# Attention and expert layer on one core: drains on GpSimd, two messages and waits moved, first chunk in halves

## The diff under test

- GpSimd drains after the scatter of each late tile but the last.
- The load of chunk 5 (the sixth) is issued at chunk 2, ahead of the rows of group 0, instead of at chunk 3.
- SyncE counts the weights of experts 0 to 3 as there before it loads those of expert 4, instead of all of them after the last load.
- VectorE's wait for the stores of the q and k parts moves from before the groups to the fifth step of group 0.
- The first chunk is loaded in two halves, with statistics and deviations for each half; its rows are normalised and transposed one by one, and ScalarE and VectorE copy one half of the transposed chunk each.

```diff
--- before.py
+++ after.py
@@ -359,6 +359,10 @@
         var_s = sem("var_s")
         rstd_s = sem("rstd_s")
         xn_s = sem("xn_s")
+        x_half_got, stats_half, var_half, rstd_half = (sem("x_half_got"), sem("stats_half"), sem("var_half"),
+                                                       sem("rstd_half"))
+        row_s = sem("row_s")
+        xt_half_sb = sem("xt_half_sb")
         xt_ready = sem("xt_ready")
         xt_sb = sem("xt_sb")
         qk_ready = sem("qk_ready")
@@ -574,7 +578,9 @@
                 src = x_rows[bass.ds(b * L + f * HALF, HALF), :].rearrange("(t p) d -> p t d", p=P)
                 sp.dma_start(x_in[:, f], src).then_inc(x_got[f], 16)
 
-            load_x(0, 0)
+            head = x_rows[0:HALF, :].rearrange("(t p) d -> p t d", p=P)
+            sp.dma_start(x_in[:, 0, 0:2], head[:, 0:2]).then_inc(x_half_got, 16)
+            sp.dma_start(x_in[:, 0, 2:TC], head[:, 2:TC]).then_inc(x_got[0], 16)
             sp.dma_start(identF[:, :], ident).then_inc(ident_in, 16)
             for i, w in enumerate((wq, wk, wv)):
                 sp.dma_start(wqkv[:, i], w.rearrange("(c p) n -> p c n", p=P)).then_inc(weights_in, 16)
@@ -608,11 +614,13 @@
 
             def chunk(b, f):
 
-                if b < B - 1:
-                    sp.wait_ge(xn_s, 2 * b + f + 1)
+                k = 2 * b + f
+                if b < B - 1 and k != 3:
+                    sp.wait_ge(xn_s, k + 1)
                     load_x(b + 1, f)
-                k = 2 * b + f
                 if k == 2:
+                    sp.wait_ge(xn_s, k + 2)
+                    load_x(b + 1, 1)
                     for g in range(2):
                         sp.wait_ge(parts_out[g], 64)
                     load_group(0, 0)
@@ -679,6 +687,9 @@
             load_weights(2)
             sp.wait_ge(st_ready, 24 * (NG - 1))
             load_weights(3)
+            for e in range(FIRST + 1):
+                sp.wait_ge(w_in[e], 32)
+                sp.sem_inc(w_ready, 1)
             sp.wait_ge(st_ready, 24 * NG)
             load_weights(4)
             sp.wait_ge(pv_s, 12 * NG)
@@ -686,7 +697,7 @@
             load_weights(6)
             sp.wait_ge(ot_ready, 2 * NG)
             load_weights(7)
-            for e in range(E):
+            for e in range(FIRST + 1, E):
                 sp.wait_ge(w_in[e], 32)
                 sp.sem_inc(w_ready, 1)
             sp.wait_ge(out_first_s, 16 * FIRST)
@@ -755,7 +766,14 @@
                 if k == CH - 3:
                     maxima_parts(0, 0)
 
-            inv_std(0, 1, stats, var_s, rstd_s)
+            pool.wait_ge(stats_half, 2)
+            pool.tensor_scalar(var[:, 0, 0:2], mv[:, 0, 0:2, 1], EPS, None, ALU.add).then_inc(var_half, 1)
+            pool.wait_ge(var_half, 1)
+            pool.tensor_tensor(rstd[:, 0, 0:2], var[:, 0, 0:2], neg_half[:, 0:2], ALU.pow).then_inc(rstd_half, 1)
+            pool.wait_ge(stats, 2)
+            pool.tensor_scalar(var[:, 0, 2:TC], mv[:, 0, 2:TC, 1], EPS, None, ALU.add).then_inc(var_s, 1)
+            pool.wait_ge(var_s, 1)
+            pool.tensor_tensor(rstd[:, 0, 2:TC], var[:, 0, 2:TC], neg_half[:, 2:TC], ALU.pow).then_inc(rstd_s, 1)
             chunks_of(chunk)
             maxima_parts(0, 1)
             pool.wait_ge(v_sb, 2 * CH)
@@ -913,6 +931,8 @@
                     out=out_rows, out_offset=bass.IndirectOffsetOnAxis(ap=ids[:, FIRST + k:FIRST + k + 1], axis=0),
                     in_=yo[:, u, D:2 * D], in_offset=None,
                     bounds_check=TOK - 1, oob_is_err=False).then_inc(out_s[u], 16)
+                if k + 1 < LATE:
+                    pool.drain()
 
 
         @block.scalar
@@ -920,6 +940,10 @@
 
             def copy_xt(k, f):
 
+                if k == 1:
+                    act.wait_ge(xt_ready, 1)
+                    act.copy(xnT[:, f, 0], ps[:, 0, :]).then_inc(xt_sb, 2)
+                    return
                 for c in range(DC):
                     act.wait_ge(xt_ready, 2 * k + c - 1)
                     act.copy(xnT[:, f, c], ps[:, c, :]).then_inc(xt_sb, 1)
@@ -1274,8 +1298,22 @@
                     if k < CH - 2:
                         row_sums(k + 2, (i,))
 
-            row_sums(0)
-            normalise(0)
+            for got, counted, rows in ((x_half_got, stats_half, (0, 1)), (x_got[0], stats, (2, 3))):
+                dve.wait_ge(got, 16)
+                for t in rows:
+                    ins = dve.bn_stats(st6[:, 0, t], x_in[:, 0, t])
+                ins.then_inc(counted, 1)
+                dve.wait_ge(counted, 1)
+                for t in rows:
+                    ins = dve.bn_aggr(mv[:, 0, t], st6[:, 0, t])
+                ins.then_inc(counted, 1)
+            for ready, rows in ((rstd_half, (0, 1)), (rstd_s, (2, 3))):
+                dve.wait_ge(ready, 1)
+                for t in rows:
+                    dve.tensor_scalar(xn[:, 0, t], x_in[:, 0, t], mv[:, 0, t, 0:1], rstd[:, 0, t:t + 1],
+                                      ALU.subtract, ALU.mult).then_inc(row_s if t < TC - 1 else xn_s, 1)
+            dve.wait_ge(xt_ready, 2)
+            dve.tensor_copy(xnT[:, 0, 1], ps[:, 1, :]).then_inc(xt_half_sb, 1)
             chunks_of(chunk)
             dve.wait_ge(max_s, 48)
             dve.tensor_tensor(mx[:, 3], mx[:, 1], mx[:, 2], ALU.max).then_inc(comb_s, 1)
@@ -1284,8 +1322,6 @@
             cent_at = E * (FC + 2 * DC)
             centT = tabT[:, cent_at:cent_at + E * DC].rearrange("p (e c) -> p c e", c=DC)
             dve.tensor_copy(centP[:, :, 0:E], centT).then_inc(cent_s, 1)
-            for f in range(2):
-                dve.wait_ge(parts_out[f], 64 * B)
 
             def residual(j, w):
 
@@ -1344,6 +1380,10 @@
             def group(n, u):
                 two, three, four = (chunk_in(n, stage) for stage in range(1, 4))
                 for s in range(NS):
+                    if n == 0 and s == 4:
+                        for f in range(2):
+                            dve.wait_ge(parts_out[f], 64 * B)
+
                     def between(h):
 
                         for out, at in (((n - 1, 1), OUT_AT[1]), ((n, 0), OUT_AT[0])):
@@ -1573,7 +1613,16 @@
                         last = transpose(ps[:, c, t * P:(t + 1) * P], xn[:, f, t, c * P:(c + 1) * P])
                     last.then_inc(xt_ready, 1)
 
-            turn(1, 0)
+            for t in range(TC):
+                if t < TC - 1:
+                    pe.wait_ge(row_s, t + 1)
+                else:
+                    pe.wait_ge(xn_s, 1)
+                for c in range(DC):
+                    last = transpose(ps[:, c, t * P:(t + 1) * P], xn[:, 0, t, c * P:(c + 1) * P])
+                    if t == TC - 1:
+                        last.then_inc(xt_ready, 1)
+            pe.wait_ge(xt_half_sb, 1)
             pe.wait_ge(weights_in, 16 * 3)
 
             in_order = ring_jobs()
```

## The program it belongs to

```python
x = x + attention(layernorm(x))        # softmax(q k^T / 4 + alibi, causal) v, then @ o_w
t = layernorm(x)                       # input of the expert layer
eid = argmax(t @ centroids.T)
alpha = sigmoid(sum(t * centroids[eid]))
xln = norm(t) * ln_g[eid] + ln_b[eid]
ffn = relu(xln @ w1[eid] + b1[eid]) @ w2[eid] + b2[eid]
out = x + (t + alpha * ffn)
```

## Baseline

| | before |
|---|---|
| median of 3 runs, us | 963.76 (959.48 to 966.95) |
| the profiled execution's own time, us | 965.63 |
| its span, us | 963.9 |
| PE busy, us | 909.5 (94%) |
| DVE busy, us | 637.5 (66%) |
| ACT busy, us | 533.1 (55%) |
| POOL busy, us | 447.9 (46%) |
| TensorE in the chain that ended last | 78% |
| VectorE in that chain | 12% |
| DMA in that chain | 2% |

### Its profile

One profiled execution on the slowest core, in us unless ns is written; L12 is line 12 of the kernel. 1 busy time (PEld: TensorE's weight loads), 2 busy tenths in 40 slices (PEclk: granted clock), 3 DMA queues, 4 the chain that ended last, 5 costly groups with the idle time before them and its releaser, 6 DMA issues.

```text
span 963.9 us, 19110 instructions
## 1 busy us (share of the span) xinstructions
PE 909.5 (94%) x6067; PEld 544.7 (57%) x6068; DVE 637.5 (66%) x2065; ACT 533.1 (55%) x913; POOL 447.9 (46%) x755
## 2 busy tenths in 40 slices
PE   5999999999999999999999999988999999999996
PEld 3645533333443343443433443455799999999995
DVE  4558778888888878888788888537544444444442
ACT  2644566676757656666566567655534444444440
POOL 3534423322238677576667675756422322322321
PEclk9999989999999999999999999999999999999999
DMA  6786754335641861663456432799311111211100
GB/s 208 189 221 164 172 68 58 43 38 68 90 55 15 134 68 38 98 68 62 79 63 82 85 37 71 244 338 276 92 47 50 50 47 45 59 46 34 49 20 1
DMA packets 68014, 88.57 MB, mean 92 GB/s; under 512 B 9899, under 2 KB 52254, under 8 KB 67746
## 3 DMA queue, kind: packets, MB, share of 16 engines
q1 hardware_dynamic: 60836, 71.36, 38.6%
q0 software_dynamic: 4992, 12.61, 4.4%
q10 hardware_dynamic: 2112, 3.68, 1.4%
HBM read 63.88 MB, written 26.10 MB: 93 GB/s over the span
## 4 chain that ended last, share of the span: by engine, by line
PE 78%; DVE 12%; POOL 3%; issue 2%; DMA 2%; SPq 1%; ACT 1%; POOLq 0%; ACTq 0%; DVEq 0%
PE ps L2037 13%; PE ps L1630 13%; PE ps L1670 13%; PE ps L2047 13%; PE ps L1651 10%; DVE ps L1217 5%; PE ps L1907 4%; PE ps L1563 4%; PE ps L1701 2%; DVE mx L1220 2%; DMA arena<-in_L_attn_x_dram 2%; PE ps L1894 2%; PE ps L1973 1%; PE ps L1956 1%; SPq L651 1%
## 5 line engine op out<-in xcount | busy, mean ns | idle before, releaser
L999 ACT ACTIVATE arena<-ps 128x1024 f32<-128x1024 f32 (+3 forms) x384 | 296.0, 813 | 115.3 <-PE ps L1651 113.4
L1217 DVE CUSTOM_DVE_ANT_0 ps<-ps,mask_home 128x512 f32<-128x512 f32 (+3 forms) x512 | 241.0, 513 | 40.6 <-PE ps L1630 36.5
L1630 PE MATMUL ps<-arena 99*128 99x512 bf16 (+3 forms) x768 | 230.5, 332 | 20.7 <-DVE mx L1217 13.4
L1630 PEld LDWEIGHTS ps<-arena 99*128 99x128 bf16 x768 | 73.4, 97 | 210.4 <-DVE mx L1217 86.7
L1651 PE MATMUL ps<-arena 102*128 102x512 bf16 (+3 forms) x768 | 189.4, 328 | 0.1
L1220 DVE TENSOR_REDUCE mx<-ps 128x1 f32<-128x512 f32 x256 | 165.6, 686 | 31.5 <-PE ps L1630 29.6
L1670 PE MATMUL ps<-arena 128*32 128x512 f32 (+3 forms) x1536 | 164.5, 500 | 0.0
L807 POOL TENSOR_SCALAR_AFFINE_SELECT arena<-arena 128x512 f32<-128x512 f32 x128 | 81.5, 637 | 154.6 <-ACT arena L999 153.6
L2037 PEld LDWEIGHTS ps<-arena 128*128 128x128 f32 x1152 | 134.3, 192 | 1.9
L2037 PE MATMUL ps<-arena 128*128 128x128 f32 x1152 | 134.4, 275 | 0.0
L2047 PE MATMUL ps<-arena 128*128 x576 | 130.3, 379 | 0.0
(11 more groups left out here) (205 smaller groups left out, 933.7 us busy)
## 6 DMA issues: line engine op xcount, KB each, us to landing
arena<-qk_parts SPq DMA_DIRECT2D x192, 128.0 KB
arena<-in_L_ffn_w_dram SPq DMA_DIRECT2D x16, 1024.0 KB, 12.6
qk_parts<-arena SPq DMA_DIRECT2D x32, 384.0 KB, 2.9
arena<-in_L_attn_x_dram SPq DMA_DIRECT2D x15, 512.0 KB, 5.3
packed_tokens<-arena SPq DMA_DIRECT2D x5, 1026.0 KB, 9.0
packed_tokens<-arena ACTq DMA_DIRECT2D x3, 1026.0 KB, 7.0
arena<-mrows SPq DMA_DIRECT2D x96, 4.0 KB, 1.8
b2r<-in_L_ffn_b_dram SPq DMA_DIRECT2D x1, 1024.0 KB
```

Of the source, the lines that this page charges most:

```text
L999: act.activation(probs[s % 3][:, 2 * p:2 * p + 2, c:], ps[:, 2 * p:2 * p + 2, c:], ACT.Exp).then_inc(exp_s, 1)
L1217: dve.tensor_tensor_reduce(src, src, maskF[:, HALF - w:], 1.0, LOW, ALU.add, ALU.max, dst).then_inc(max_s, 1)
L1630: pe.matmul(ps[:, score_bank(n, s, h), 0:chunk_cols(s)], q_aug[u][0:KS, t // 4, h, (t % 4) * P:(t % 4 + 1) * P], k_aug[u][0:KS, h, c * HAL ...
```

## Expected

The prediction took TensorE to bound the kernel nearly everywhere, so only its waits could be won: 1.5 + 2.5 + 2.2 + 0.5 = 6.7 us, from 963.76 to 957.0 us, range 951.5 to 961.5 us.

## On the chip

The edit saved 1.5% of the run time.

| | before | after |
|---|---|---|
| median, us (4 runs each, on one chip) | 964.59 (959.48 to 966.95) | 949.63 (948.20 to 950.70) |
| ratio of the times | | 0.985 (95% interval 0.981 to 0.989) |
| the profiled execution's own time, us | 965.63 | 950.70 |
| its span, us | 963.9 | 949.0 |
| PE busy, us | 909.5 | 905.3 |

The kernel became 1.5% faster. On other chips the kernel before took 962.3 us (7 runs) and 962.9 us (8 runs).

A forecast was written before the change was run, and what follows sets the result against it.

The forecast's parts named there:

- the start: First chunk: row-by-row transposes and two engines copying give about 1.2 us, an earlier first half 0.3: 1.5 us.
- the sixth load of x: Fifth chunk: issued about ten microseconds sooner, the load is there, sparing VectorE's idle time and TensorE's wait: 2.5 us.
- the messages on the weights: After the groups: TensorE's 2.22 us wait goes, as the first four experts' weights should be there: 2.2 us.
- the end and the moved wait: Program's end after the last scatter, and VectorE's moved wait: an allowance of 0.5 us together.
- a drain hides in GpSimd's idle time: Late tiles: GpSimd idles 4.86 us before a scatter, so a drain shorter than this hides.
- The way to slower: Late tiles: 35 drains lasting until scatters land, 5.7 us each, add 28 us, about 985 us; slower by over 1%: 0.04.
- VectorE would give back more than TensorE's gap: Fifth chunk: VectorE stays nearly full, so some delay beyond TensorE's 2.00 us gap returns; within the load's 2.5 us.

## Looking back

### Why the prediction was right or wrong

The prediction was 957.0 us with a range of 951.5 to 961.5, and the kernel took 949.63 us: the direction was right, the gain more than twice as large as the 6.7 us that were forecast. It summed 1.5 us for the start, 2.5 for the sixth load of x, 2.2 for the messages on the weights, and 0.5 for the end and the moved wait together.

**The main cause of the measured outcome** is the pair that got 0.5 us. In the profiled executions it is worth 8.7 of the 14.9 us: 5.1 for the drains and 3.6 for the moved wait. In medians it is worth less: these two parts alone, put into the kernel before, brought it from 962.3 us to 955.44, a gain of 6.9 us and nearly half of the whole gain of 15.0. The drains' 5.1 us were all there, so 1.8 us are left for the moved wait; the median with that wait alone put back, 951.39 us against 949.63, says the same. This step of the prediction failed, by 6.4 us in the medians and 8.2 in the profiled pair, where forecast and measurement are 7.4 us apart. The other three terms came to the forecast sum of 6.2 us in the profiled executions (2.0, 3.7 and 0.5 us for 1.5, 2.5 and 2.2), but that is luck: one was 1.7 us too large, and 1.6 us of another was a fall of the clock that not every execution has. The median of before in the measured pairs was 0.8 us above the 963.76 us that the forecast started from.

**The drains (allowed almost nothing, 5.1 us measured).** In the kernel before, 7.67 us lie between the start of the last scatter and the end of the span, and in 5.3 of them SyncE waits at the program's final barrier. With the drains it is 2.60 and 0.2 us; with the drains taken out of the new kernel, 7.7 and 5.3 us, and 954.22 us in all; with drains in the first half of the tiles only, 4.0 and 1.6 us. The barrier waits for a drain of GpSimd that ends the program: it takes 7.66 us before, 2.37 with the drains and 3.96 with half of them, while the last scatter has landed after 2.1 us each time. So the end of the program waited for something that GpSimd's indirect DMAs leave behind, which grows with their number since the last drain. What it is on the chip, no run here shows. The prediction had the tail in view (a scatter at 956.23 us of a 963.9 us span), but did not ask what filled it, and took the drains only as a possible cost.

**That a drain hides in GpSimd's idle time** was right. The idle time ahead of a scatter is 4.86 us before and 4.85 after. The way to slower was drains that last until the scatter has landed, at 5.7 us each, 28 us in all; the 5.7 stands in no row. The drains did last until their scatter had landed, each 0.1 to 0.5 us longer. But the scatters landed 2.1 to 3.6 us after their issue (median 2.6), and the drains took 2.4 to 4.7 us (median 3.7), which is shorter than the idle time, so nothing was lost.

**The moved wait (3.6 us measured).** VectorE waited 1.44 us ahead of its first maximum in group 0, and TensorE 1.36 us for that maximum. Behind this gap the granted clock of TensorE was 0.50 from 124 to 130 us, in which eight matmuls took 1.94 us instead of 1.06. With the wait moved to the fifth step, VectorE waits 0.17 us and the clock stays at 1.00. With the wait alone put back, both came back, and the group's work ran 3.69 us later. In these executions a gap was thus worth more than twice its own length, and the prediction priced the gaps at their length. In the kernel before with the drains and the moved wait alone, the same stretch was again 3.6 us shorter. That only 1.8 us are left in the medians is not fully explained: with the wait put back, the profiled execution lacked a fall of the clock near 657 us that the whole change had (16 matmuls in 3.72 us instead of 5.40).

**The sixth load of x (2.5 us forecast, 3.7 measured).** The mechanism was right: statistics without a wait at 55.06 us, and no gap of 2.00 us in TensorE. With the load alone put back, the gap was 1.44 us, the transposes of that chunk came only 1.53 us later and the clock did not fall. The size of 3.7 is therefore 1.5 for the place of the load as measured there, 0.6 for the longer gap of before (2.00 us) and 1.6 for a fall of the clock (0.50 from 66 to 68 us) that the profiled execution of before had and that one did not. The idea that VectorE would give back more than TensorE's gap was not borne out.

**The start (1.5 us forecast, 2.0 measured).** The mechanism was right and the size near: the first projection starts at 10.31 us instead of 12.56, though a table load of ScalarE (1.28 us), which had run at 0.82 us, now stands between the transposes and the first copy. The prediction has the projection start 2.70 us after the transposes in before; that is counted from their start at 9.86 us, and from their end it is 0.76. One kernel with the same start (the drains left out) had a lead of 2.9 us at the second chunk's projections, so the 2.0 is good to about 1 us.

**The messages on the weights (2.2 us forecast, 0.5 kept).** The wait of 2.22 us is gone and the first multiplication with the weights is 2.40 us further ahead. But it is not the end of this stretch. VectorE's routing work comes behind it, where TensorE waits 1.31 and 1.18 us for VectorE. With the messages alone put back, the first multiplication came 1.95 us later, the next large one 0.56 and the last scatter 0.70. The two traces differ there by more than that (2.15 us at the next large one), as before had a fall of the clock at the first multiplication (2.94 us instead of 1.88); after had one at the next (5.40 us instead of 3.72), and kept 0.46 us. Without a fall there, as in the profiled executions of two other kernels (one with the moved wait put back, one with the load of x put back), the stretch from the last output projection to the last scatter gave 2.4 and 2.2 us on before, whose own fall (1.1 us) is part of that. So the term failed in its path: the prediction took the message for the last wait of the stretch.

In that stretch VectorE waits 0.40 us for a store of tokens that ScalarE issued at 638.03 us; the chain of waits has it landing 15.22 us later, while the weights' loads run, where the median of these stores is 7.1 us. In before the slowest of them took 14.3 us. The Trainium skill, "DMA: Bandwidth & Descriptors", section "Issuing engines are not separate DMA queues", says that DMAs started by ScalarE, SyncE or GpSimd run on the same 16 DMA engines and interleave. The 15.22 us agree with that; no run here took the weights' loads away.

**What stays open.** The clock fell behind gaps of 1.36 us followed by 0.35 us (group 0), 1.78 us (with the load alone put back, at 630 us), 2.00 us (fifth chunk) and 2.22 us (message), and did not behind gaps of 1.20, 1.44 and 1.91 us in kernels with only some of the parts. What decides it, no run shows, nor which executions have the fall. The falls whose cost was read above cost 1.6, 1.7 and some 2.3 us (the 3.6 of group 0 less 1.3 of gap), so the exact share of each part depends on the pair of executions that is compared. Why ScalarE's table load moved is open too: the first copy waits for TensorE in both kernels.

### What to carry to other kernels

Look at what lies behind the last instruction of the span and at the final barrier: where many indirect DMAs of GpSimd were issued, a drain in each tile, in time in which GpSimd idles anyway, took 5.1 us off the end here. Price a gap of TensorE by the granted clock behind it and not by its length alone: 1.4 us of waiting cost 3.6 in the profiled executions, and 1.8 in the medians. Before a wait is counted as gain, find the next wait of the same stretch; here the message came 2.4 us sooner and VectorE's work left only 0.5 to 0.7 of it.

### What the runs showed of the hardware

- The end of the program grows with the indirect DMAs that GpSimd has issued since its last drain: 7.7 us behind the start of the last scatter for 78 of them, 4.0 for 33, 2.6 with a drain in each tile. Estimated from the first two, 0.08 us each. The time is that of GpSimd's drain at the end (7.66, 3.96 and 2.37 us).
- A drain of GpSimd put behind a scatter took 2.4 to 4.7 us, where the scatters landed after 2.1 to 3.6. In idle time it did not hold up the tiles: the idle time of 4.86 us ahead of a scatter stayed 4.85.
- A gap of 1.4 us can bring the granted clock to half for some 7 us (from before 124 until 130 us), and gaps of 1.20, 1.44 and 1.91 us elsewhere left it at 1.00. Two of four executions of one kernel had a mean granted clock of 1.000, the others 0.997 and 0.996.
- ScalarE's table load (1.28 us) can stand ahead of the wait of the first copy or behind it: it ran at 0.82 us in before and at 8.29 us in after, though the first copy waits for TensorE in both.
